# Message layers: one form tile in eight goes to PE and ACT; attention projections in two banks

**Profiler page.** How to read it: one execution, slowest core, us unless ns; L and a number is a source line. 1 busy time by engine, 2 the same in 40 slices (tenths; PEclk the granted TensorE clock), 3 DMA queues, 4 the chain that set the end, 5 groups by cost and what they waited for, 6 DMA issues and landing times.

```text
span 502.6 us, 7230 instructions; the slowest of 8 cores (491.7 to 502.6 us)
## 1 busy us (share of the span) xinstructions
PE 451.5 (90%) x2666; PEld 161.8 (32%) x2666; DVE 407.3 (81%) x414; ACT 227.4 (45%) x421; POOL 195.8 (39%) x301
## 2 busy tenths in 40 slices
PE   2798899999998979689899999999999979999883
PEld 1223233333333223133233333333443314333332
DVE  5889999999999899689797662887453496999786
ACT  2013322332323438666586686677567422232223
POOL 2344777446455289777020000001033015566341
PEclk9979999999999999899899999999999996999795
DMA  4620000000000000000000000000000000000001
GB/s 92 220 87 14 10 9 14 11 9 12 14 10 9 0 1 1 1 1 1 0 1 1 0 1 0 1 0 0 1 6 11 1 8 9 9 8 17 3 0 42
DMA packets 12490, 8.00 MB, mean 16 GB/s; under 512 B 10272, under 2 KB 11296, under 8 KB 12456
## 3 DMA queue, kind: packets, MB, share of 16 engines
q1 hardware_dynamic: 11672, 6.20, 4.4%
q0 software_dynamic: 352, 1.08, 0.8%
q10 hardware_dynamic: 432, 0.26, 0.5%
HBM read 4.66 MB, written 0.52 MB: 10 GB/s over the span
## 4 chain that ended last, share of the span: by engine, by line
PE 75%; DVE 9%; ACT 8%; issue 5%; DMA 2%; POOL 2%; ACTq 0%; POOLq 0%; DVEq 0%
PE wide L935 21%; PE sums_b L356 18%; PE wide L343 9%; DVE pairs L486 4%; PE side L954 3%; PE sums_b L954 3%; PE misc L280 3%; ACT r_sb L444 3%; PE misc L371 3%; PE side L671 2%; PE side L760 2%; PE misc L316 2%; PE misc L378 2%; PE sums_b L760 1%; DMA rows<-in_row_pack 1%
## 5 line engine op out<-in xcount | busy, mean ns | idle before, releaser
L486 DVE TENSOR_TENSOR pairs<-wide,c_neg 128x1024 f32<-128x1024 f32 x186 | 218.6, 1216 | 19.6 <-PE wide L343 16.0
L935 PE MATMUL wide<-pairs,w 128*128 128x512 f32 x256 | 122.8, 615 | 2.3 <-ACT pool_tile L942 1.9
L356 PE MATMUL sums_b<-pairs,windows 128*32 128x512 f32 x768 | 107.3, 632 | 4.9 <-ACT r_sb L444 4.2
L909 DVE TENSOR_TENSOR pairs<-p,q 128x2048 f32<-128x2048 f32 x32 | 73.2, 2291 | 40.1 <-PE wide L935 29.3
L942 ACT ACTIVATE pool_tile<-wide,cols 128x1024 f32<-128x1024 f32 x64 | 71.0, 1115 | 46.3 <-PE wide L935 45.7
L343 PE MATMUL wide<-spread,sel 32*128 32x512 bf16 x372 | 74.6, 402 | 16.3 <-DVE pairs L486 11.3
L935 PEld LDWEIGHTS wide<-pairs,w 128*128 128x128 f32 x256 | 45.4, 190 | 71.1 <-issue 67.4
L343 PEld LDWEIGHTS wide<-spread,sel 32*128 32x128 bf16 x372 | 17.7, 91 | 117.4 <-DVE pairs L486 82.2
L509 POOL TENSOR_TENSOR a_full<-a_sb,rows 128x128 f32<-128x128 f32 x23 | 14.4, 626 | 89.3 <-ACT a_sb L419 89.2
L732 DVE TENSOR_TENSOR pairs<-p,wide 128x2048 f32<-128x2048 f32 x19 | 42.3, 2275 | 4.1 <-ACT wide L702 4.1
L743 POOL TENSOR_TENSOR pool_tile<-p,q 128x2048 f32<-128x2048 f32 x11 | 39.6, 3623 | 7.3 <-PE sums_b L760 3.7
(11 more groups left out here) (188 smaller groups left out, 522.5 us busy)
## 6 DMA issues: line engine op xcount, KB each, us to landing
spread<-parts SPq DMA_DIRECT2D x142, 16.0 KB
w<-in_mats SPq DMA_DIRECT2D x1, 768.0 KB, 10.3
rows<-in_row_pack SPq DMA_DIRECT2D x1, 640.0 KB, 8.0
adj_rows<-in_adj_rows_d POOLq DMA_DIRECT2D x1, 512.0 KB, 5.3
adj_loops<-in_adj_diag POOLq DMA_DIRECT2D x1, 512.0 KB, 6.6
x<-in_x_nodes SPq DMA_DIRECT2D x1, 512.0 KB, 9.4
x_t<-in_x_feats SPq DMA_DIRECT2D x1, 384.0 KB, 7.5
adj_blocks<-in_adj_cross SPq DMA_DIRECT2D x1, 320.0 KB, 5.9
```

Source lines behind the costliest of these rows:

```text
L356: m = nc.tensor.matmul(near_sums[32 * q:32 * q + 32, :], windows[:, s % 4, q, 32 * k:32 * k + 32], pairs[:, pairs_slot(s, k), q * CH:(q + ...
L486: nc.vector.tensor_tensor(pairs[:, pairs_slot(s, k), b * 2 * CH:(b + 1) * 2 * CH].rearrange("p (i d) -> p i d", d=D), near_bank(s, k, b)[: ...
L909: nc.vector.tensor_tensor(tile_out(forms[:, form_slot("l2", tile), :]), a, c, ALU.add).then_inc(l2["formed"], 1)
L935: m = nc.tensor.matmul(wide[h][:, c * CH:(c + 1) * CH], w[:, W2C, :], forms[:, form_slot("l2", tile), (2 * h + c) * CH:(2 * h + c + 1) * C ...
```

**Timings so far.**

| | before |
|---|---|
| time, median of 3 | 508.15 us (505.63 to 508.73) |
| profiled execution: its own time / its span | 504.43 / 502.6 us |
| PE busy | 451.5 us (90%) |
| DVE busy | 407.3 us (81%) |
| ACT busy | 227.4 us (45%) |
| POOL busy | 195.8 us (39%) |
| chain that ended last, by engine | PE 75%, DVE 9%, ACT 8% |

**Reference program.**

```python
def layer0(h, adj, w1, b1, w2, b2):          # two message layers
    for l in range(2):
        ai = h @ w1[l][:, :d].T; aj = h @ w1[l][:, d:].T
        m = relu(ai[:, :, None, :] + aj[:, None, :, :] + b1[l])
        h = h + (((m @ w2[l].T) + b2[l]) * adj[..., None]).sum(axis=2)
    return h
def layer1(h, adj, ...):                     # attention
    pre = (h_self @ A1_i)[:, :, None, :] + (h_nb @ A1_j)[:, None, :, :] + A1_b
    scores = relu(pre) @ A2_w + A2_b         # masked, softmax, times h_nb
def layer2(x, adj, ...):                     # layer norm of every pair's vector
    h = relu(hi[:, :, None, :] + hj[:, None, :, :] + b1)
    out = einsum('bij,bijh->bih', adj, layernorm(h @ W2 + b2))
def layer3(X, A, W, b):                      # normalised adjacency product
    return relu((A_norm @ X) @ W.T + b)
```

**Modification.** In steps 3 to 14 and 17 to 22 the second tile of the step (k = 0, b = 1) is spread into a bank of its own (`side`); PE adds c itself by four matmuls with an identity, the moving operand being c in a high and a low part of type float32r. ACT writes the high part, POOL the low one, and ACT rectifies the finished tile into `pairs`. DVE leaves that tile out and the gather leaves out its c. The other seven tiles go through the two wide banks in turn. In the attention layer the projections of group 1 go through two banks in turn and earlier, those of layer 2 too; the first tile of layer 2 is formed and rectified in halves.

```diff
+def near_by_act(s, k, b):
+
+    return (k, b) == (0, 1) and (3 <= s < NEAR_L0 - 1 or NEAR_L0 < s < NEAR - 1)
...
+        c_parts = sb("c_parts", [P, 2, 2, D], F32R)
+        ident_r = sb("ident_r", [P, P], F32R)
...
         def near_bank(s, k, b):
-            return side if near_in_side(s, k) else wide[b]
+            return side if near_in_side(s, k) or near_by_act(s, k, b) else wide[near_wide(s, k, b)]
+
+        def near_spread_act(pe, s, k, b):
+
+            n = NEAR_ACT.index((s, k, b))
+            after(pe, near["rectified"], n)
...
+            for h in range(2):
+                of_quarter = slice(RG * (2 * b + h), RG * (2 * b + h) + RG)
+                nc.tensor.matmul(side[:, h * CH:(h + 1) * CH], sel[of_quarter, :],
+                                 spread[of_quarter, s % 2, k * CH:(k + 1) * CH], start=True, stop=False)
+            pe.wait_ge(near["c_high"], n + 1)
+            pe.wait_ge(near["c_low"], n + 1)
+            for h in range(2):
+                for part in range(2):
+                    m = nc.tensor.matmul(side[:, h * CH:(h + 1) * CH], ident_r[:, :],
+                                         c_parts[:, n % 2, part, :].unsqueeze(1).to_broadcast([P, 4, D]),
+                                         start=False, stop=(part == 1))
+            m.then_inc(near["spreaded_act"], 1)
+
+        def near_rectify(act, s, k, b):
+
+            n = NEAR_ACT.index((s, k, b))
+            act.wait_ge(near["spreaded_act"], n + 1)
+            after(act, near["weighted"], 4 * s + k - 3)
+            nc.scalar.activation(pairs[:, pairs_slot(s, k), b * 2 * CH:(b + 1) * 2 * CH], side[:, :], ACT.Relu) \
+                .then_inc(near["rectified"], 1)
...
         def near_weigh(pe, s, k):
 
-            pe.wait_ge(near["maxed"], 8 * s + 2 * k + 2)
+            pe.wait_ge(near["maxed"], maxed_through(s, k))
+            if near_by_act(s, k, 1):
+                pe.wait_ge(near["rectified"], rectified_through(s, k))
...
+            if near_by_act(s, 0, 1):
+                n = NEAR_ACT.index((s, 0, 1))
+                after(act, near["rectified"], n - 1)
+                after(act, near["c_low"], n - 1)
+                nc.scalar.copy(c_parts[:, n % 2, 0, :], near_p[:, 2 * P:3 * P]).then_inc(near["c_high"], 1)
...
         def near_form(s, k, b, v):
 
-            v.wait_ge(near["spreaded"], 8 * s + 2 * k + b + 1)
+            if near_by_act(s, k, b):
+                return
+            v.wait_ge(near["spreaded"], NEAR_DVE.index((s, k, b)) + 1)
...
+        def l1_lin_bank(g, j):
+
+            return misc[:, :] if g == 1 and j in (2, 4) else proj
...
+                    if g == 1:
+                        nc.scalar.mul(q_wide[:, g * CH:(g + 1) * CH], bank, -1.0).then_inc(l1["q_out"], 1)
...
+            for rows_of in (slice(0, 16), slice(16, 32)) if tile == 0 else (slice(0, 32),):
+                nc.vector.tensor_tensor(out_of[:, rows_of], a[:, rows_of], c[:, rows_of], ALU.add) \
+                    .then_inc(l2["formed"], 1)
...
+                near_act_rectify(act, s)
                 near_act_out(act, s)
...
-            lin_at = (7, 9, 10, 12, 14)
+            lin_at = (7, 8, 8, 9, 9)
```

More of the change, by code:

```diff
@@ L22 @@
 BF16 = mybir.dt.bfloat16
+F32R = mybir.dt.float32r
 AX = mybir.AxisListType
@@ L75 @@
 FORM_ORDER = ([("l1", 0, n) for n in range(DVE_TILES[0])] + [("l1", 1, n) for n in range(EARLY)]
-              + [("l2", 0), ("l1", 1, EARLY), ("l2", 1), ("l1", 1, EARLY + 1)]
-              + [("l2", tile) for tile in range(2, NG * TILES)])
+              + [("l2", 0), ("l2", 1), ("l1", 1, EARLY), ("l2", 2), ("l1", 1, EARLY + 1)]
+              + [("l2", tile) for tile in range(3, NG * TILES)])
 def form_slot(*form):
@@ L86, in pairs_slot, with maxed_through, rectified_through @@
     return (k + len(FORM_ORDER)) % 4 if s >= NEAR_L0 else k
+def near_by_act(s, k, b):
+    return (k, b) == (0, 1) and (3 <= s < NEAR_L0 - 1 or NEAR_L0 < s < NEAR - 1)
+NEAR_TILES = [(s, k, b) for s in range(NEAR) for k in range(4) for b in range(2)]
+NEAR_DVE = [tile for tile in NEAR_TILES if not near_by_act(*tile)]
+NEAR_ACT = [tile for tile in NEAR_TILES if near_by_act(*tile)]
+def maxed_through(s, k=3):
+    return sum(tile[:2] <= (s, k) for tile in NEAR_DVE)
+def rectified_through(s, k=3):
+    return sum(tile[:2] <= (s, k) for tile in NEAR_ACT)
 def place(g, pos):
@@ L241, in program @@
         sel_ready = sem("sel_ready")
+        ident_r_ready = sem("ident_r_ready")
         masked = sem("masked")
@@ L245, in program @@
         dinv_steps = sem("dinv_steps")
-        near = sems("near", "t_filled xt_out ac_filled a_out c_out split flat0 flat1 windowed spreaded "
-                            "maxed weighted r_out selected rt_filled rt_out o_filled o_out fin x_new")
+        near = sems("near", "t_filled xt_out ac_filled a_out c_out split flat0 flat1 windowed spreaded spreaded_act "
+                            "maxed rectified c_high c_low weighted r_out selected rt_filled rt_out o_filled o_out fin x_new")
         flat, flat_low = [near["flat0"], near["flat1"]], sem("flat_low")
@@ L321, in near_in_side, with near_wide @@
             return s == NEAR_L0 and k < 3
+        def near_wide(s, k, b):
+            n = NEAR_DVE.index((s, k, b))
+            first = NEAR_DVE.index((NEAR_L0, 3, 0))
+            return (n - first) % 2 if l2b(s) else (n + maxed_through(NEAR_L0 - 1)) % 2
         def near_bank(s, k, b):
-            return side if near_in_side(s, k) else wide[b]
+            return side if near_in_side(s, k) or near_by_act(s, k, b) else wide[near_wide(s, k, b)]
+        def near_spread_act(pe, s, k, b):
+            n = NEAR_ACT.index((s, k, b))
+            after(pe, near["rectified"], n)
+            if s == NEAR_L0 + 1:
+                pe.wait_ge(near["maxed"], maxed_through(NEAR_L0, 2))
+            if s == NEAR_L0 + 2:
+                pe.wait_ge(l2["blocks_out"], 2 * NG)
+            if s == NEAR_L0 + 3:
+                pe.wait_ge(l2["sum_out"], NG)
+            if n == 0:
+                pe.wait_ge(ident_r_ready, 1)
+                pe.wait_ge(b2c_out, 1)
+            for h in range(2):
[16 more added lines that the diff above has]
+                .then_inc(near["rectified"], 1)
         def near_spread(pe, s, k, b):
-            n = 8 * s + 2 * k + b
+            if near_by_act(s, k, b):
+                near_spread_act(pe, s, k, b)
+                return
+            n = NEAR_DVE.index((s, k, b))
             if k == 0 and b == 0:
@@ L338, in near_spread @@
                 after(pe, near["maxed"], n - 1)
-            if (s, k) == (NEAR_L0, 3):
-                pe.wait_ge(l2["squared"], 2 * NG * TILES - 1 + b)
+            if (s, k, b) in ((NEAR_L0, 3, 0), (NEAR_L0, 3, 1)):
+                pe.wait_ge(l2["squared"], 2 * NG * TILES - 1 + near_wide(s, k, b))
             for h in range(2):
@@ L369, in near_gather @@
             blocks = near_blocks(s)
[L370 to L373, removed]
+            nc.tensor.matmul(near_p[:, 0:P], r_own[:, s % 2, :], ident[:, :], start=True, stop=False)
+            nc.tensor.matmul(near_p[:, 0:N], c_pos[:, s % 4, 0, :], blocks[:, 0:N], start=False, stop=False)
+            if near_by_act(s, 0, 1):
+                of_dve = [side_b[:, N:P].rearrange("p (q k c) -> p q k c", q=2, k=4)[:, :, 1:, :]
+                          for side_b in (near_p, blocks)]
+            else:
+                of_dve = [near_p[:, N:P], blocks[:, N:P]]
+            nc.tensor.matmul(of_dve[0], c_pos[:, s % 4, 1, :], of_dve[1], start=False, stop=True) \
                 .then_inc(near["rt_filled"], 1)
@@ L419, in near_copy_ac @@
             nc.scalar.copy(a_sb[:, s % 2, :], near_p[:, 0:P]).then_inc(near["a_out"], 1)
-            after(act, near["maxed"], 8 * (s - 3))
+            after(act, near["maxed"], maxed_through(s - 4))
             after(act, near["rt_filled"], s - 3)
@@ L456, in near_copy_o, with near_act_rectify @@
             nc.scalar.copy(o_sb[:, s % 2, :], near_t).then_inc(near["o_out"], 1)
+        def near_act_rectify(act, s):
+            if near_by_act(s, 0, 1):
+                near_rectify(act, s, 0, 1)
         def near_act_out(act, s):
@@ L602, in near_pool, with near_c_low @@
                 near_split(g_eng, s + 2)
+                near_c_low(g_eng, s + 2)
+        def near_c_low(g_eng, s):
+            if near_by_act(s, 0, 1):
+                n = NEAR_ACT.index((s, 0, 1))
+                g_eng.wait_ge(near["c_out"], s + 1)
+                g_eng.wait_ge(near["c_high"], n + 1)
+                after(g_eng, near["rectified"], n - 1)
+                nc.gpsimd.tensor_tensor(c_parts[:, n % 2, 1, :], c_pos[:, s % 4, 1, :],
+                                        c_parts[:, n % 2, 0, :].bitcast(F32), ALU.subtract).then_inc(near["c_low"], 1)
         def near_flatten(eng, s, part, signal):
@@ L612, in near_sp @@
         def near_sp(sp, s):
-            after(sp, near["spreaded"], 8 * (s - 1))
+            after(sp, near["spreaded"], maxed_through(s - 2))
```

(97 more changed lines are left out.)

**Predicted.** PE was taken to become the limit of a message step, about 11.4 us, 1.8 us more. 508 + 31 for the steps - 4 for attention = 535 us; expected 534 us, 8 in 10 between 515 and 545 us.

**Outcome.** The edit cost 7.0% of the run time.

| | before | after |
|---|---|---|
| time, median of 4 | 507.33 us | 547.86 us |
| ratio after / before | 1 | 1.0698 (95% interval 1.0594 to 1.0801) |
| spans of the cores, profiled execution | 491.7 to 502.6 us | 535.0 to 550.2 us |
| DVE busy on the slowest core | 407.3 us (81%) | 390.7 us (71%) |

The change made the kernel 7% slower. The ratio leaves out two of the four runs after, the profiled one among them, in which one die ran slower than the other at a lower granted clock. With the ratio the time after is 507.33 x 1.0698 = 542.7 us.

A forecast was written before the change was run, and what follows sets the result against it.

The forecast's parts named there:

- PE stands behind the rectifying pass: Message steps: PE's output product waits for ACT's copy of rt, made after the rectifying; about 1.5 us, in 17 steps.
- The four matmuls: PE in a message step: four more matmuls of 512 columns, about 0.8 us if the new type runs at that rate.
- the base of 9.2 us: Message step: PE's time without its about 0.4 us to spare, before the added matmuls and the wait; 9.2 us.
- The attention part: Attention layers: earlier projections take back part of DVE's 4.07 us of waiting, the halved first tile a little; about -4 us.
- The other side: Message steps: stall hides behind waiting tiles, matmuls cost half; about 9.3 us a step, 499 us; over 1% faster: 0.12.

**Why the prediction was right, and where its sum was off.**

The main cause of the 7% is the order on ACT (a rectifying pass of 1.02 us ahead of a copy that PE waits for, 1.52 us a step) together with four added matmuls on PE (0.95 us a step), in a step in which PE had nothing to spare. With ACT's two copies put ahead of the rectifying and nothing else altered the kernel fell from 1.0698 to 1.0174 times the time before; with the four matmuls taken out as well it fell to 0.9788. So 5.2% of the time (26.5 us) is the order, 3.9% (19.5 us) the matmuls, and what is left of the change gives back 2.1% (10.7 us): about +35 us in all. The shares hold for this sequence of edits; with the matmuls taken out first the kernel became slower (1.1714), since the granted clock fell. On the cores whose mean clock was 0.98 or more the spans give 27.1 us for the order, 17.6 us for the matmuls and 3.8 us given back.

- **The verdict.** The prediction said slower with a chance of 0.82, at 534 us in 515 to 545. The median of all runs was 547.86 us, 3 us above that range, and the time by the ratio (1.0698) 542.7 us, inside it.
- **PE stands behind the rectifying pass.** Predicted: 1.5 us in 17 steps, because ACT rectifies before it copies rt, and PE's next instruction waits for that copy. The trace after shows PE idle for 1.27 us in 17 steps until ACT had copied rt, and changing only ACT's order took the step from 12.02 to 10.50 us. The size is 1.52 us; this step was right.
- **The four matmuls.** Predicted about 0.8 us, from a pair of bf16 matmuls of 512 columns that the row shows as 0.39 us; measured 0.95 us, the difference between the step with them (10.50 us) and without (9.55 us), both with ACT's order mended. Each is then 0.24 us, a quarter of what a float32 one of 128x512 takes in a row of four (3.70 us for four). The term was too small by 0.15 us. The Trainium skill, "FP8 and Floating Point Precision", section "TensorE Precision Notes", says that true FP32 takes four passes through the array and the reduced form only truncates on reading; the trace agrees, with 0.92 us for a float32 matmul beside 0.24 us for a float32r one.
- **The step that was off: the base of 9.2 us.** The prediction took PE's 0.4 us of waiting in a step as time to spare, which goes once DVE is relieved, and counted from 9.2 us. That term was mis-sized: with one tile in eight off DVE, no stall at the output product and no added matmuls, the step took 9.55 us, and 9.62 before. Of the 0.07 us, 0.05 came with the gather's new order and 0.02 with DVE's relief. PE's wait for DVE went, but its wait for ACT's copy of r grew by the same time, from 0.25 to 0.46 us: the second spread behind a weighing came 0.21 us sooner (1.58 us after the weighing's start instead of 1.79), and the next weighing began 2.42 us after it in both kernels. Hence 9.55 + 0.95 + 1.52 = 12.02 us, where the prediction had 11.4 us (its terms 9.2 + 0.8 + 1.5 add up to 11.5): +2.4 us a step instead of +1.8, about 41 us in 17 steps instead of 31.
- **The attention part.** Predicted -4 us from DVE's wait of 4.07 us; alone it gave a ratio of 0.9974 (0.9944 to 1.0005), -1.3 us, and -1.8 us on the cores at a clock of 0.98 or more. The wait did vanish, but another of DVE's waits grew from 0.9 to 5.5 us, and PE, busy 94% of the stretch in both kernels, stood for 1.72 us behind it.
- **Why the sum still came near.** Steps are counted on cores whose clock stayed at 2.4 GHz: the least disturbed core went from 491.7 to 535.0 us, +43.3 us. The metric goes by the slowest core, and before that one lost more to the clock: core 6 spanned 502.6 us at a mean clock of 0.956, core 7 491.7 us at 0.980, and one interval between two output products took 13.5 us on core 6 and 10.7 us on core 7. The two misses (a step too short, and no thought of the clock) partly cancel, and that is luck.
- **The other side.** The rival put forward was that the stall hides behind tiles that wait in both banks and that the new matmuls cost half of the estimate. Neither held: DVE ran out of tiles and waited 3.29 us a step, and the matmuls cost 0.95 us.

Without the matmuls and with ACT's order mended the slowest core took 2.1% less than before, while the attention part alone gave 0.26%, though the message steps of both are within 0.02 us (9.55 and 9.57 us). At the same clock the two kernels are 2.0 us apart; the rest is the clock. It fell on seven of eight cores at the start of the steps that close layer 2, where PE waited up to 1.6 us for DVE, and on none once a tile there went to ACT. That this wait made the clock fall is likely and not shown: in the kernel before, with the same wait, it fell on six of eight cores and stayed up on two.

**What to carry to other kernels.**

Work may be moved off a full engine only to one with room: here PE waited only 3.9 us in 100, so relieving DVE of 1.2 us a step gave 0.02 us in the message steps, and what PE took over was paid in full. It did pay where PE waited for DVE's tiles, at the start of the steps that close layer 2. When an engine that serves others gets a long instruction, it belongs behind the short copies that the others wait for next: swapping two calls was worth 5.2% of this kernel. And before a stall of 1 to 2 us in PE's stream is taken for its length, look at the granted clock right after it.

**What the hardware showed that was not expected.**

Taking work away from PE made the kernel slower still. With the four added matmuls left out and the stall of 1.37 us kept in each step, the kernel took 1.1714 times the time before, and its cores had a mean granted clock of 0.795 to 0.859, where the change as made had 0.946 to 0.978. On one core PE was fully busy from 66 to 68 us, then for 0.63 us of the next 2, and the clock was 0.50 from 72 to 74 us. A step at 2.4 GHz took 10.96 us there and one at 1.2 GHz 17.54 us. The Trainium skill, "TensorE: Matmul & The Clock Gate", section "What's actually happening", says that the clock is set by how busy PE has been recently; the trace agrees in that the fall came after the stall. With the stall removed and the same matmuls left out, the cores kept 0.973 to 0.984. The change as made has a stall of about the same length and kept 1.00 through most of its steps, with single falls: one step of 16.00 us in place of 12.02 on core 0. So the matmuls that cost 0.95 us a step also kept the clock up. Why they suffice was not tried.
